# A DLRM tower with a two-layer compressed interaction: four PSUM banks instead of two for the chained stream of layer 2

**Profile.** The page is one execution under the profiler, slowest core; times in us unless marked ns, Lnnn a source line. Parts: engine busy times, 40 slices in busy tenths (PEclk is TensorE's granted clock), DMA queues, the critical chain, the costliest instruction groups (busy, mean ns, idle before and its releaser), DMA issues.

```text
span 1876.5 us, 32807 instructions
## 1 busy us (share of the span) xinstructions
PE 1763.3 (94%) x7080; PEld 1298.4 (69%) x7080; DVE 1572.8 (84%) x4741; ACT 1379.1 (73%) x4502; POOL 1317.3 (70%) x1036
## 2 busy tenths in 40 slices
PE   0399999999999999999999999999999999999998
PEld 0277777777777777777767777777777777777763
DVE  1259898988998899889979889888998898888884
ACT  1387777877787788777868778877887777778750
POOL 7678777877777687777767778777777765566530
PEclk9999999999999999999999999999999999999999
DMA  3566666666566566665656656665666666656440
GB/s 99 150 136 142 143 152 127 144 148 143 126 148 147 119 149 151 147 125 136 151 114 143 151 119 148 150 147 117 148 150 145 130 141 149 136 131 147 81 76 0
DMA packets 131701, 248.76 MB, mean 133 GB/s; under 512 B 24129, under 2 KB 53057, under 8 KB 131426
## 3 DMA queue, kind: packets, MB, share of 16 engines
q0 software_dynamic: 45056, 138.44, 41.1%
q1 hardware_dynamic: 86498, 109.02, 18.3%
HBM read 100.57 MB, written 12.59 MB: 60 GB/s over the span
## 4 chain that ended last, share of the span: by engine, by line
PE 85%; DVE 7%; issue 3%; POOL 2%; ACT 1%; DMA 1%; DVEq 0%; SPq 0%; ACTq 0%
PE bank L588 30%; PE bank L590 26%; PE bank L589 26%; DVE chain L480 4%; POOL rows L234 2%; PE bank L607 1%; DVE run L514 1%; PE bank L659 1%; DVE pair_z L430 1%; ACT work L347 1%; PE bank L651 0%; PE bank L649 0%; PE bank L650 0%; DVE run L540 0%; POOL pair_lo L246 0%
## 5 line engine op out<-in xcount | busy, mean ns | idle before, releaser
L347 ACT ACTIVATE work<-bank,x_rows 128x128 f32<-128x128 f32 x4096 | 1170.1, 381 | 358.4 <-PE bank L590 346.9
L480 DVE SCALAR_TENSOR_TENSOR chain<-bank,x_rows,chain 128x128 f32<-128x128 f32 x3072 | 855.3, 342 | 90.2 <-PE bank L590 81.4
L588 PE MATMUL bank<-w_h,cur_h 128*128 128x512 f32 x2048 | 851.3, 416 | 33.6 <-DVE chain L480 28.6
L589 PE MATMUL bank<-w_h,cur_l 128*128 128x512 f32 x2048 | 804.8, 393 | 0.0
L590 PE MATMUL bank<-w_l,cur_h 128*128 128x512 f32 x2048 | 804.3, 393 | 0.0
L588 PEld LDWEIGHTS bank<-w_h,cur_h 128*128 128x128 f32 x2048 | 386.3, 189 | 268.7 <-DVE chain L480 173.8
L260 POOL TENSOR_TENSOR scaled_sum<-work 128x512 f32<-128x512 f32 x256 | 336.4, 1314 | 172.6 <-ACT work L347 159.0
L590 PEld LDWEIGHTS bank<-w_l,cur_h 128*128 128x128 f32 x2048 | 386.9, 189 | 85.3
L589 PEld LDWEIGHTS bank<-w_h,cur_l 128*128 128x128 f32 x2048 | 387.6, 189 | 64.1
L480 DVE SCALAR_TENSOR_TENSOR chain<-bank,x_rows,scaled_sum 128x128 f32<-128x128 f32 x1024 | 286.1, 341 | 116.0 <-PE bank L590 109.8
L246 POOL TENSOR_TENSOR pair_lo<-pair_z,pair_hi 128x1024 fp32r<-128x1024 f32 x128 | 307.0, 2399 | 84.5 <-ACT pair_hi L326 52.2
(11 more groups left out here) (53 smaller groups left out, 610.7 us busy)
## 6 DMA issues: line engine op xcount, KB each, us to landing
work<-work POOLq DMA_DIRECT2D x256, 512.0 KB, 4.8
rot<-turned SPq DMA_DIRECT2D x256, 256.0 KB, 4.9
base<-turned SPq DMA_DIRECT2D x64, 256.0 KB, 4.7
turned<-columns SPq DMA_DIRECT2D x256, 32.0 KB
last_hl<-turned SPq DMA_DIRECT2D x128, 64.0 KB, 4.2
rows<-tbl,ids_now POOLq DMA_INDIRECT x256, 3.9
turned<-columns SPq DMA_DIRECT2D x256, 16.0 KB
work<-w SPq DMA_DIRECT2D x1, 2048.0 KB, 10.2
```

The source lines that it names most:

```text
L347: mul = act.activation(scaled[:, d, g, N * j:N * j + N], bank[:, U_SCALED + g % 2, N * j:N * j + N], ACT.Copy, scale=x_rows[:, r % 8, f, d ...
L480: dve.scalar_tensor_tensor(chain[:, d, j, :], bank[:, U_CHAINED + g % 2, N * j:N * j + N], x_rows[:, slot % 8, GROUP * (GROUPS + g) + j, d ...
L588: pe.matmul(acc, wh, hi, start=start, stop=False)
L589: pe.matmul(acc, wl, hi, start=False, stop=False)
```

**Timings so far.**

- median of 3 runs: 1877.26 us
- the profiled execution: its own time, its span: 1878.35 us, 1876.5 us
- granted TensorE clock, mean: 0.992
- TensorE busy: 1763.3 us (94%), 7080 matmuls
- VectorE busy: 1572.8 us (84%)
- ScalarE busy: 1379.1 us (73%)
- GpSimd busy: 1317.3 us (70%)
- chain of work that ended last: PE 85%, DVE 7%, issue 3%, POOL 2%, ACT 1%

**Computes.**

```python
e = jnp.stack([tbl_f[ids[:, f]] for f in range(32)], axis=1)   # (1024, 32 fields, 32 columns d), f32
x0 = prev = e
for W in filters:                  # two layers of 128; W is (32*32, 128), then (32*128, 128)
    z = jnp.einsum('bhd,bmd->bhmd', x0, prev)
    z = z.reshape(b, h * m, d)
    cur = jax.nn.relu(jnp.einsum('bpd,pn->bnd', z, W[0]))
    prev = cur
    outs.append(cur)
z = jnp.sum(jnp.concatenate(outs, axis=1), axis=-1)            # (1024, 256)
h = jnp.concatenate([z, dense_ctx], axis=1)
h = jnp.maximum(h @ W_top1 + b_top1, 0.0)                      # 512
h = jnp.maximum(h @ W_top2 + b_top2, 0.0)                      # 256
y = h @ W_top3
```

**Modification.** The chained stream's groups go through banks 2, 3, 6 and 7 in turn instead of 2 and 3. Banks 6 and 7 were used only for the transposed features at the end; these go to bank 5 (that of the base rows) and bank 7. TensorE's wait ahead of chained group n asks for VectorE to have finished group n - 4 instead of n - 2.

```diff
-        U_SCALED, U_CHAINED, ACC1, BASE, FEATURES = 0, 2, 4, 5, 6
+        U_SCALED, ACC1, BASE = 0, 4, 5
+        U_CHAINED, FEATURES = (2, 3, 6, 7), (5, 7)
...
-            act.activation(feat2[:, 0:COLS], bank[:, FEATURES, :], ACT.Copy).then_inc(feat2_ready, 1)
+            act.activation(feat2[:, 0:COLS], bank[:, FEATURES[0], :], ACT.Copy).then_inc(feat2_ready, 1)
...
-            act.activation(feat2[:, COLS:B], bank[:, FEATURES + 1, :], ACT.Copy).then_inc(feat2_ready, 1)
+            act.activation(feat2[:, COLS:B], bank[:, FEATURES[1], :], ACT.Copy).then_inc(feat2_ready, 1)
...
-                    dve.scalar_tensor_tensor(chain[:, d, j, :], bank[:, U_CHAINED + g % 2, N * j:N * j + N],
+                    dve.scalar_tensor_tensor(chain[:, d, j, :], bank[:, U_CHAINED[g], N * j:N * j + N],
...
-                    wait_count(pe, chained, GROUP * (n - 1))
-                    group_products(bank[:, U_CHAINED + g % 2, :], GROUP * (GROUPS + g), d,
+                    wait_count(pe, chained, GROUP * (n - 3))
+                    group_products(bank[:, U_CHAINED[g], :], GROUP * (GROUPS + g), d,
...
-                    mm = pe.matmul(bank[:, FEATURES + half, P * t:P * t + P], feat2_rows[:, 4 * half + t, :],
+                    mm = pe.matmul(bank[:, FEATURES[half], P * t:P * t + P], feat2_rows[:, 4 * half + t, :],
```

**After the run.** The kernel now needs 4.9% less time.

The kernel after takes 1786.32 us, the median of 4 runs (1785.3 to 1787.44), against 1877.76 us (4 runs) for the kernel before in the same comparison: ratio 0.9511, 95% interval 0.9495 to 0.9528. It is 91.4 us faster.

What follows compares the result with a forecast made beforehand. TensorE and VectorE were taken to share the limit in the steady part. Recovering 1.5 us of the 2.5 us lost per block over 62 blocks gave 1877 - 93 = 1784 us, range 1755 to 1830 us.

Steps and rivals of the forecast that it cites:

- 62 blocks x 1.5 us = 93 us: Whole run: 1.5 us of the 2.5 us lost per block is recovered in 62 blocks, 93 us off 1877 us.
- The floor of 24.7 us per block: TensorE's steady blocks: 109 matmuls of 0.227 us each, unhindered, need 24.7 us per block.
- a loss of 2.5 us: TensorE's steady blocks before the change: 27.2 us each, 2.5 us over the floor.
- VectorE's own stalls: VectorE starving while layer 1's products run, 129.6 us or 2.5 us per block: claimed to stay.
- The end: The end of the kernel: claimed to be unchanged, as was the layer 1 set-up.
- the two engines have the same mean load at different moments: Steady blocks: TensorE needs 24.7 us and VectorE 24.6 us per block, but their demands peak at different moments.
- the layer 1 stretch pays the deficit back: Layer 1's part of each block: makes up the deficit of about 3 us built in the dense stretch.
- the dense stretch and the running sum build a deficit of about 3 us: Each block: seven slots of 0.28 us excess, then the 2 us sum; two more slots of 1.36 us nearly hold it.
- the scaled stream keeps two banks and ScalarE will stop TensorE now and then: Scaled stream: ScalarE's longer side operations stop TensorE at times, one reason to count 1.5 of 2.5 us per block.
- the way that the prediction named for a slower kernel: TensorE's stop moves to another in-order wait, as ScalarE's rounding; blocks 0.2 us dearer, 1890 us; chance of slower 0.03.

**Why the prediction was right, and which steps of it were not.**

**The main cause.** TensorE stood still because it could be only one chained group ahead of VectorE. VectorE's side operations make it slower than TensorE for a stretch of each block (1.64 us against 1.36 us for each slot of one scaled and one chained group) and TensorE's layer 1 products let it catch up later. Two more groups of lead let TensorE run through the stretch. From 300 to 1700 us the waits of TensorE's weight loads for VectorE's chain fell from 144.0 us in 325 to 1.3 us in one, and a block went from 27.2 to 25.73 us. With four banks in rotation but the old lead of one group the kernel took 1877.3 us, as before; with the two spare banks given to ScalarE's stream, 1874.3 us. So the lead over VectorE is shown to be the cause, and neither the banks as such nor PSUM depth in general. About 6 of the 91 us (an estimate from the matmuls' 0.43 and 0.227 us) come by way of TensorE's clock, which was at its lower level for 30.7 us before and for 17.1 us after, in stretches behind long stops.

**The sum of 62 blocks x 1.5 us = 93 us, giving 1784 us.** The total came out: the mean block from 300 to 1700 us lost 27.2 - 25.73 = 1.5 us, and the kernel 91.4 us. The 63 block lengths, from the first to the last of layer 1's closing products, shrank from 1693.0 to 1605.4 us, which is 87.7 us or 1.39 us each; the median one went from 26.67 to 25.35 us, 1.3 us less. But the 1.5 us was put down as a share of the loss and not built up from the waits, so how near it came is in part luck, and three of the terms around it were off:

- The floor of 24.7 us per block, under a loss of 2.5 us. No kernel here had its ordinary block under 25.3 us, not even that with four banks and VectorE's side operations cut to a few columns. In one block after the change (1066.67 to 1092.02 us) 104 of 109 matmuls start 0.22 to 0.24 us apart and five 0.31 to 0.43 us, which makes the 0.6 us. So only 1.9 us of the 2.5 us could be had.
- VectorE's own stalls, which were to stay. Its waits for TensorE's products fell from 129.6 to 79.4 us, from 2.5 to 1.5 us per block.
- The end, which was to be unchanged. From the last of layer 1's closing products to the end 109.3 us became 104.8 us; ten waits of weight loads for VectorE's chain, 7.8 us, stood there before and none after. The set-up of layer 1 was unchanged, 74.1 us.

**The step that the two engines have the same mean load at different moments, and that the layer 1 stretch pays the deficit back.** Right, and it is what a fixed cost per group would not give. With two banks and the side operations cut to a few columns, the waits for VectorE fell to 29.5 us in 28, the kernel took 1792.0 us, and two thirds of its blocks took the same 25.3 us as with four banks. The same cut with four banks took 1763.0 us, so the lead was then worth 29.0 us instead of 91.4.

**The step that the dense stretch and the running sum build a deficit of about 3 us, nearly what two more slots of 1.36 us hold.** This is the step that failed: the deficit was taken too large and the depth with it. A lead of two groups instead of three already gave 1789.5 us, 88 of the 91 us, and an ordinary block of 25.35 us as with three. Two things were left out. First, the lead of one group already holds some: in the block read before the change the side operations begin at 901.30 us and the first wait ends at 904.71 us, in the third slot, after about 2 or 3 x 0.28 = 0.6 to 0.8 us of excess. With one slot more that makes 2.0 to 2.2 us, against 7 x 0.28 = 2.0 us of excess in the dense stretch. Second, after that stretch two slots without a side operation pay back 0.6 us (VectorE's four chain operations take 1.04 us from start to start, TensorE's slot 1.36 us) before the running sum comes, and from there on layer 1's products stretch TensorE's own slots from 1.36 to about 2.04 us (three more matmuls of 0.227 us). The excess was added up as if neither were there. This account is worked out from the rows; the time with a lead of two is what shows that the step failed. The range did not suffer, because the change brought more depth than was needed.

**The reason that the scaled stream keeps two banks and ScalarE will stop TensorE now and then.** Right: 45.6 us of weight-load waits for ScalarE from 300 to 1700 us, where there had been 0.2 us. Of the 113 waits 103 are of 0.2 to 0.6 us, 25.5 us together, about two per block. The large ones come once per tile of eight blocks. The kernel after, around one of them:

```profile
814.27 2.22 DVE L440 TENSOR_TENSOR fifth<-rows 128x512 f32<-128x512 f32 x1
```

```profile
816.52 0.63 ACT L364 ACTIVATE rows<-fifth 128x512 fp32r<-128x512 f32 x1 [2.04 <-DVE fifth L440]
817.05 2.15 ACT L348 ACTIVATE work<-bank,x_rows 128x128 f32<-128x128 f32 x8
```

```profile
818.23 0.19 PEld L589 LDWEIGHTS bank<-w_h,cur_h 128*128 128x128 f32 x1 [2.47 <-ACT work L348]
```

VectorE's operation on the fifth product ends late, ScalarE, which works in order, waits 2.04 us for it before it scales the next group, and TensorE waits 2.47 us for ScalarE. The kernel before had the same stop at the same place in a tile, with the same wait of ScalarE; only VectorE was the last to release TensorE:

```profile
636.05 0.63 ACT L363 ACTIVATE rows<-fifth 128x512 fp32r<-128x512 f32 x1 [2.04 <-DVE fifth L439]
```

```profile
637.71 0.19 PEld L588 LDWEIGHTS bank<-w_h,cur_h 128*128 128x128 f32 x1 [2.38 <-DVE chain L480]
```

From 300 to 1700 us there were six such stops of TensorE before, of 2.38 to 2.62 us (15.0 us), and six after, of 2.47 to 2.78 us (15.4 us). This is the way that the prediction named for a slower kernel (the lead moves the stop to another in-order wait). The stop did move, at the same price: the lead over VectorE does not shorten it, and it made the blocks no dearer.

**What is still open.** The 29 us that the lead still brings with the side operations cut divide, block by block, into 15.2 us in the last ten blocks, 4.9 us at one place near the middle, some 6 us at the ends of tiles and 3.3 us at the end of the kernel. For the last ten the runs show the cause: VectorE's long running sums are there with two banks and with four, and only with two does the block grow beyond 25.3 us. The others were read from the traces and not tested one by one.

**What to carry to other kernels.**

When two engines have nearly the same mean load per iteration but different moments of load, look at the waits in both directions: here TensorE waited for VectorE in one part of each block and VectorE for TensorE in the other, 144.0 and 129.6 us in 1,400 us. Of that, more depth between them recovered 77 us (3.0 more blocks of 25.73 us in the same 1,400 us) without any work being removed. Give the depth to the pair that shows waits both ways; the same two banks were worth 91 us in one stream and 3 us in the other. Size it by the largest running excess beyond what the present depth already holds, step by step through the iteration, and not by the sum of the excesses: one more group would have done here (1789.5 us against 1786.3 us), and the fourth bank was spare.

**What the runs showed of the hardware.**

VectorE's running sum, whose two inputs and output are all in SBUF, has no fixed duration. On 512 columns its median was 2,325 ns before the change and its shortest 678 ns; cut to 32 columns it still took from 178 to 3,947 ns. Its end goes by GpSimd's. Before the change 53 of its 56 executions ended 0.55 to 0.56 us after the end of an arithmetic operation of GpSimd that they overlapped; the other three overlapped none and took 678 to 692 ns. VectorE's operation on the fifth product, with both inputs in SBUF too, goes the same way: seven of eight took 2.05 to 2.30 us and ended 0.55 us after such an operation, the one that overlapped none took 693 ns. Cut to 32 columns, nearly all of them ended 0.05 to 0.06 us after one, even where three such operations of GpSimd followed each other without a gap: a sum of 3.93 us from 1458.10 to 1462.03 us, with GpSimd at work from 1455.88 to 1461.97 us. VectorE's pair products, which read one input from PSUM, kept a mean of 674 to 678 ns in the full kernels. The Trainium skill, page "SBUF — State Buffer", section "Who interferes with whom", says that a VectorE instruction with two SBUF inputs contends with a GpSimd instruction that reads SBUF, one of the two waiting in full; this trace agrees, with 178 ns against 3,947 ns for the same instruction, and here the wait lasted over three GpSimd instructions in a row. So some 1.6 us of what looked like the sum's work (2,325 less 678 ns) is read as waiting, and is part of the burst that the longer lead absorbs. No run took GpSimd's operations away to test it.

TensorE's clock fell from its upper to its lower level (2.4 to 1.2 GHz) for 3.4 us after a standstill of TensorE of some 2 us, as at 637.95 us before the change; it did so behind four of the six stops at a tile in 1,400 us before the change and behind two of the six after it. At the lower level a matmul of 512 columns started every 0.427 us instead of every 0.227 us.

Near the middle of the run VectorE stops twice in a chain group with no releaser in the profile (2.54 and 3.56 us before the change; the second 3.43 us after it). TensorE's wait behind it was 4.34 us before the change and is 1.28 us with the longer lead. What the stop itself is stays open.
